# Other column groups for two lone products, a copy between two ReLUs, and unread products in the turn between layers

## The chip, the cores and the metric

The kernel runs on one core of a Trainium2 chip. The metric is the device time of one execution in microseconds (us), as the median of several runs. The engines are called as in the profile: PE is TensorE (PEld its weight loads), DVE is VectorE, ACT is ScalarE, POOL is GpSimd, SP is SyncE. L2047 stands for line 2047 of the kernel before.

## The reference

The input is 1250 rows of 512 values and 40,000 edges, of which the graph layers use weights, sources and destinations as they are, sorted by destination. Three blocks follow each other; the first two read the same normalised rows.

```python
xn = layernorm(x)
for l in range(4):                                  # graph layers, h starts as xn
    m   = relu(h[src] + edge_weight * We[l] + be[l])       # one message an edge
    agg = segment_sum(m, dst, num_segments=1250)
    t   = ((1 + eps[l]) * h + agg) @ W1[l] + b1[l]
    t   = relu(batchnorm(t) * gamma[l] + beta[l])
    h   = relu(t @ W2[l] + b2[l])
x = x + h + linear_attention(xn)                    # 8 heads, elu + 1 feature map
x = x + top1_expert_ffn(layernorm(x))               # 8 experts
```

Nearly all that concerns this change is the line of the messages and the sum over destinations, in layers 1 to 3, and the step from one layer's rows to the next layer's.

## The kernel before, in words

**Steps.** The edges are cut into chunks of 768, six tiles of 128 edges each. In layer 0 every chunk is gathered. In layers 1, 2 and 3 (MIXED) fifteen chunks, the picked ones, are computed in another way, and 38 steps remain. A step is six tiles, one row of 512 values an edge:

- POOL issues six indirect DMAs (`gather`, L963) from the table of rows in memory into one of four slots of `ring`. The gathers of step j wait until the sums of step j-4 are done (`parts_done`), since they overwrite that slot.
- VectorE adds the edge term to each tile (`add_tiles`, L1185) and builds one-hot matrices of 32 destinations a tile (L1167).
- ScalarE takes the ReLU in two halves of three tiles (`relu`, L1800).
- TensorE multiplies each tile by its one-hot (`group_sums`, each product by `mm`, L2047; rows `ring,onehot`). A one-hot has 32 columns, so a product fills a quarter of the array, a column group; the three chunks of a set lie in groups 0 to 2 of one bank of PSUM, and products in different groups run side by side. All products are f32, and each shows as two records in the profile.

**Sets.** Three steps make a set. When its last step is summed, ScalarE copies the bank (`parts_copy`, L1809, `parts<-ps`), TensorE transposes the copy (`fold_set`, L2128) and VectorE adds it to the layer's sums (L1225). The first sum of the next set waits for the copy's semaphore `parts_out`, since the sets of these layers are summed in the same bank one after the other.

**Picked chunks.** Fifteen lists q of ten row tiles stand for them. For each row tile TensorE forms the edges' rows by three bf16 products (`take_rows`, rows `ring,zT` or, for the first list, `ring,first_list`), ScalarE takes the ReLU (`pick_relus`, L1840), and TensorE sums them by destination with a product (`place_rows`, rows `zT,xT`) into a second bank. A table says which of the four column groups each of a list's ten places goes to, and which of them start or end a sum. ScalarE copies the bank (`pick_copy`, L1894), TensorE transposes it (`fold_picked`, L2222), VectorE reduces and adds (L1239, L1240). List 0 is taken at the start of a layer. The others are spread over the steps: `TAKE_STEPS` gives six lists three steps each (of 14) and eight lists two. In a list of two steps, four places stand at the first step's sums and six at the next list step's; of the four, two are set among the sums and two follow behind them, both in group 3, ahead of what else TensorE has in that step.

**The order on an engine.** Every engine's program is written out by hand. For a step of layers 1 to 3 ScalarE has: both halves of the ReLU, work beside (attention, early products of the dense layer), the first three ReLUs of picked rows, the copy of a set that this step ended, `pick_copy`, the later ReLUs of picked rows. TensorE has: the first takes, the sums with the places between them, folds, the later takes, work beside.

**Turn between layers.** The rows of a layer come out of the dense layer as ten row tiles. ScalarE takes the ReLU (`cut_row`, L1858), and TensorE transposes each tile (`columns_of`, L2473), 4 transposes for each, waiting for `row_cut` and from tile 4 on for ScalarE's `begin_sums` (L1864), which empties the bank into the next layer's sums. Behind these transposes TensorE starts the next layer with the takes of list 0: the first six as far as the three banks for takes and their ReLUs allow, then the sums of step 1. On POOL's side the next layer's first 18 tiles are gathered in the order in which the sources' rows are stored, then the rest of the ring.

The lines of the table of column groups and of the wait at the turn, as they stand before:

```python
LANE = [(s % G, s < G, s + G >= SW) for s in range(SW)]
LATER_LANE = [(3, s == 0, False) for s in range(SW - G)] + [(0, True, True), ...
...
g, start, stop = (LANE if q < 1 else LATER_LANE)[s]
...
pe.wait_ge(row_cut, l * NT + max(t + 1, 8))
if t >= 4:
    pe.wait_ge(agg_init, l * (NT - 1) + t - 3)
```

Of the kernel before, what the change touches and what calls it, by code (L numbers as in the profile page):

```python
# [5 lines left out]
def build_gps_block(nc, io, out):  # L6
# [4 lines left out]
    P = 128  # L11
# [40 lines left out]
    MIXED = (1, 2, 3)  # L52
# [72 lines left out]
    def width_of(l):  # L125
        return EVERY - 1 if l in MIXED else G
# [6 lines left out]
    def chunks_of(l, s):  # L133
        if l in MIXED:
            return [c for c in range(s * EVERY + 1, (s + 1) * EVERY) if c not in picked] + ([0] if s == 0 else [])
        return [(s - 1) * G + 1 + i for i in range(G)] if s > 0 else [0]

    NSET = [EVEN if l in MIXED else EVEN + 1 for l in range(L)]
# [3 lines left out]
    def last_step(l, s):  # L142
        return sum(sum(c > 0 for c in chunks_of(l, x)) for x in range(s + 1)) if l in MIXED else s * width_of(l)


    def copies_at(l, j):

        return [s for s in range(NSET[l] - 1) if (1 if s == 0 else last_step(l, s)) == j] if l in MIXED else sets_at(l, j, COPY_BEHIND)

    def sets_at(l, j, behind):  # L150

        return [s for s in range(NSET[l] - 1) if last_step(l, s) + behind == j]

    COPY_BEHIND, FOLD_BEHIND, FLUSH_BEHIND = 1, 2, 3
# [14 lines left out]
    def step_at(l, j):  # L169
        if l not in MIXED or j > AHEAD_STEPS + 1:  # L170
            return j
        return AHEAD_STEPS + 1 if j == AHEAD_STEPS else None
# [32 lines left out]
    TAKE_STEPS = [0, 3, 3, 3, 3, 3, 2, 2, 2, 2, 2, 2, 2, 2, 3]  # L205
# [26 lines left out]
    LANE = [(s % G, s < G, s + G >= SW) for s in range(SW)]  # L232
    LATER_LANE = [(3, s == 0, False) for s in range(SW - G)] + [(0, True, True), (1, True, True), (2, True, True), (3, False, True)]


    def copy_at(j):
        return next((q for q in range(1, NQ) if TAKE_AT[q] + TAKE_STEPS[q] == j), None)
# [113 lines left out]
    with ExitStack() as ctx:  # L351
        def sb(name, shape, dt=f32):
            return ctx.enter_context(nc.sbuf_tensor(name, shape, dt))
# [187 lines left out]
        ident = sb("ident", [P, P])  # L541
# [53 lines left out]
        ps = [ctx.enter_context(nc.psum_tensor(f"ps{i}", [P, 512], f32)) for i in range(8)]  # L595
# [1180 lines left out]
        def _(a):  # L1776
# [16 lines left out]
            def relu(l, j, only=None):  # L1793

                for p, part in enumerate(parts_of(l, j)):
                    if only not in (None, p):
                        continue
                    a.wait_ge(summed, l_sums(l, j) + p + 1)
                    at = rows_of(l, j)[:, part.start:part.stop, :]
                    a.activation(at, at, ACT.Relu).then_inc(relu_done, 1)  # L1800

            def parts_copy(l, s):

                a.wait_ge(parts_done, JB[l] + done(l, last_step(l, s)))

                if SB[l] + s >= 2:
                    a.wait_ge(window_done, SB[l] + s - 1)
                q, b = slice(0, len(chunks_of(l, s)) * WIN), (SB[l] + s) % 2
                a.activation(parts[q, b, :], set_bank(l, s)[q, :], ACT.Copy).then_inc(parts_out, 1)  # L1809
# [86 lines left out]
            def messages(l):  # L1896
                if l in MIXED:
                    first_pieces(l)
                    tiles = tiles_of(l, 0)[0]
                    pick_relus(l, tiles[:TAKES])  # L1900

                    g = [SPARE in group for group in STORED].index(True)
                    a.wait_ge(windows_stored[g], stored(l, STORED[g]))
                if l in MIXED:
                    relu(l, 1)
                    pick_relus(l, tiles[TAKES:FIRST_TAKES])
                    relu(l, 2)
                    pick_relus(l, tiles[FIRST_TAKES:NEXT_TAKES])
                    relu(l, 0)
                    relu(l, AHEAD_STEPS, 0)  # L1910
                    pick_relus(l, tiles[NEXT_TAKES:])
                    relu(l, AHEAD_STEPS, 1)
                    pick_copy(l, 0)
                else:
                    relu(l, 0)
                for j in range(1, NJ[l]):
                    if fine_of(l, j) is not None:
                        beside(l, j)
                        early_copy(l, early_of(l, j - 1))
                        relu_fine(l, j)  # L1920
                        continue
                    if step_at(l, j) is not None:
                        relu(l, step_at(l, j))
                    if l not in MIXED:
                        for s in copies_at(l, j):
                            parts_copy(l, s)
                    beside(l, j)
                    early_copy(l, early_of(l, j - 1))
                    if l in MIXED:
                        first, later = tiles_of(l, j)  # L1930
                        pick_relus(l, first)
                        for s in copies_at(l, j):
                            parts_copy(l, s)
                        if copy_at(j) is not None:
                            pick_copy(l, copy_at(j))
                        pick_relus(l, later)
# [95 lines left out]
            for i in range(NS + 1):  # L2032
# [6 lines left out]
                if i >= 1:  # L2039
                    j = i - 1  # L2040
# [4 lines left out]
        def _(pe):  # L2045
            def mm(o, lhsT, rhs, start, stop):
                return nc.tensor.matmul(o, lhsT, rhs, start=start, stop=stop)  # L2047
# [149 lines left out]
            def place_rows(l, T):  # L2197

                q, s = divmod(T, SW)
                g, start, stop = (LANE if q < 1 else LATER_LANE)[s]  # L2200
                pe.wait_ge(pick_relu, QB[l] * SW + T + 1)
                if s == 0 and QB[l] + q > 0:
                    pe.wait_ge(pick_out, QB[l] + q)
                if T == 0:
                    pe.wait_ge(first_placed, MIXED.index(l) + 1)
                a, m = divmod(s, SW // 2)
                mm(pick_bank[g * WIN:(g + 1) * WIN, :], pick_oh[q % 2][:, a, m * WIN:(m + 1) * WIN], picks[T % NH],
                   start, stop).then_inc(pick_summed, 1)
# [255 lines left out]
            def columns_of(l):  # L2464

                for t in range(NT):
                    r = row_tile(l, t)[1]

                    pe.wait_ge(row_cut, l * NT + max(t + 1, 8))
                    if t >= 4:  # L2470
                        pe.wait_ge(agg_init, l * (NT - 1) + t - 3)
                    for c in range(KD):
                        ins = pe.transpose(turn_bank[t % 4][:, c * P:c * P + r], rowbuf[0:r, t, c * P:(c + 1) * P], ident[0:r, 0:r])  # L2473
                    ins.then_inc(rowT, 1)
# [82 lines left out]
            for i in range(NS + 3):  # L2557
                if 1 <= i <= NS:

                    j = i - 1  # L2560
# [16 lines left out]
                if 2 <= i <= NS + 1:  # L2577

                    j = i - 2
# [6 lines left out]
                if i >= 3:  # L2586

                    j = i - 3
# [26 lines left out]
```

## Time and profile before

| what | value |
|---|---|
| time, median of 3 runs | 1890.06 us (1883.67 to 1891.89) |
| time of the profiled execution | 1908.96 us |
| its span | 1907.2 us |
| TensorE busy | 1540.1 us, 81% |
| VectorE busy | 1175.6 us, 62% |
| GpSimd busy | 1000.7 us, 52% |
| ScalarE busy | 960.6 us, 50% |
| mean granted TensorE clock | 0.911 |

The profile is of one execution, which took longer than any of the three timed ones; durations and gaps are read from it, and the time is compared with the median. The span runs from the first to the last instruction of the profile; 1.8 us of the execution lie around it. Matmuls overlap, so busy times of PE can exceed what a sum of separate products would need, and a busy engine is not by itself the one that sets the time: the chain of waits and the timelines show what ended each wait. "remote" stands where the records do not show which instruction released a wait.

### The profile page before, as it was taken

To read this page: it belongs to the slowest core of one execution; us is meant where nothing else is said; L and a number is where in the kernel's file an instruction comes from. 1 tells how busy PE (TensorE), PEld (TensorE's weight loads), DVE (VectorE), ACT (ScalarE), POOL (GpSimd) and SP (SyncE) were. 2 spreads that over 40 slices of the span, in tenths; PEclk is the share of its full clock that TensorE was granted. 3 is DMA by queue.
4 is the path that set the end of the run, shared out by engine and by line. 5 is a ranking of instruction groups with operands and counts; after the bars stand their busy time and mean duration, and the time that the engine had idled before them with its cause. 6 is when DMAs were issued, how large, how long until landed. Compare 5 with 4: busy or idle time off the path is not lost.

```text
span 1907.2 us, 22242 instructions
## 1 busy us (share of the span) xinstructions
PE 1540.1 (81%) x7080; PEld 652.7 (34%) x7080; DVE 1175.6 (62%) x2385; ACT 960.6 (50%) x1265; POOL 1000.7 (52%) x1037
## 2 busy tenths in 40 slices
PE   2777778776798778898888887998978788997888
PEld 1232233224343323333442222333432223334455
DVE  6657767675656566565573775566565656664644
ACT  3434333342455555666555555666456556664411
POOL 3776665665515566566155566664155666661033
PEclk8798889887898988999998998999989999998989
DMA  7665665565536566666265676565366666673743
GB/s 257 187 179 152 180 185 161 170 188 172 152 103 185 173 212 182 183 188 190 64 210 176 184 203 182 170 194 163 109 212 173 196 188 186 188 210 109 284 126 118
DMA packets 118959, 335.81 MB, mean 176 GB/s; under 512 B 22112, under 2 KB 26292, under 8 KB 118582
## 3 DMA queue, kind: packets, MB, share of 16 engines
q0 software_dynamic: 82416, 268.97, 48.7%
q1 hardware_dynamic: 35014, 62.78, 10.4%
q10 hardware_dynamic: 1408, 2.56, 0.4%
q8 instruction: 63, 1.03, 0.2%
q14 instruction: 58, 0.48, 0.1%
HBM read 316.13 MB, written 19.98 MB: 176 GB/s over the span
## 4 chain that ended last, share of the span: by engine, by line
PE 48%; DVE 17%; another core or an unknown queue 13%; issue 11%; ACT 9%; DMA 1%; DVEq 1%; POOL 0%; ACTq 0%; POOLq 0%
PE ps L2047 44%; DVE ring L1185 9%; ACT ring L1800 5%; ACT zT L1840 2%; PE ps L2128 1%; PE ps L2222 1%; PE ps L2473 1%; DVE aggT L1225 1%; DVEq L1216 1%; DVE ring L1546 1%; DVE onehot L1174 1%; DMA ring<-in_x 1%; PE ps L2575 0%; ACT parts L1809 0%
## 5 line engine op out<-in xcount | busy, mean ns | idle before, releaser
L963 POOL DMA_INDIRECT ring<-x_table,idxT x978 | 955.4, 977 | 732.0 <-issue 272.1
L1185 DVE SCALAR_TENSOR_TENSOR ring<-ps,wT,ring 128x512 f32<-128x512 f32 x894 | 602.0, 741 | 5.4 <-issue 1.3
L1800 ACT ACTIVATE ring<-ring 128x1536 f32<-128x1536 f32 x310 | 448.2, 1481 | 199.0 <-DVE ring L1185 143.7
L2047 PE MATMUL ps<-ring,onehot 128*32 128x512 f32 x1956 | 406.9, 670 | 86.3 <-ACT ring L1800 62.2
L2047 PE MATMUL ps<-ring,zT 128*128 128x512 bf16 x1260 | 321.9, 402 | 54.3 <-issue 29.4
L2047 PE MATMUL ps<-zT,xT 128*32 128x512 f32 (+1 forms) x854 | 319.0, 619 | 54.2 <-issue 36.4
L1840 ACT ACTIVATE zT<-ps 128x512 f32<-128x512 f32 x387 | 219.4, 599 | 227.4 <-remote 104.4
L2047 PEld LDWEIGHTS ps<-ring,zT 128*128 128x128 bf16 x1260 | 123.0, 102 | 230.7 <-issue 89.0
L2047 PE MATMUL ps<-aggT,w 128*128 128x256 f32 (+2 forms) x512 | 156.5, 457 | 11.4 <-DVE aggT L1225 5.8
L2047 PEld LDWEIGHTS ps<-zT,xT 128*32 128x32 f32 (+1 forms) x854 | 66.6, 120 | 241.4 <-issue 181.4
L2047 PEld LDWEIGHTS ps<-ring,onehot 128*32 128x32 f32 x1956 | 72.4, 114 | 202.3 <-ACT ring L1800 97.2
L2047 PE MATMUL ps<-w,zT 128*125 128x512 f32 (+2 forms) x320 | 138.4, 593 | 1.0 <-ACT zT L1958 1.0
L1225 DVE TENSOR_TENSOR aggT<-ps,aggT 128x128 f32 x167 | 48.5, 291 | 128.5 <-PE ps L2128 61.9
L2047 PEld LDWEIGHTS ps<-aggT,w 128*128 128x128 f32 x512 | 101.8, 204 | 66.2 <-issue 43.8
L1254 DVE TENSOR_TENSOR xT<-iota,slot_rel 128x320 f32<-128x320 f32 x45 | 22.0, 488 | 105.8 <-PE ps L2047 52.0
L2047 PEld LDWEIGHTS ps<-w,zT 128*125 128x125 f32 (+2 forms) x320 | 59.8, 188 | 79.6 <-issue 71.4
L1251 DVE BATCH_NORM_STATS2 stats<-ps 128x6 f32<-128x256 f32 (+1 forms) x48 | 24.0, 516 | 94.6 <-PE ps L2047 52.5
L2047 PE MATMUL ps<-ring,xT 128*32 128x512 f32 x126 | 66.8, 613 | 6.8 <-issue 5.1
L1239 DVE TENSOR_REDUCE lg<-ps 128x128 f32<-128x512 f32 x45 | 31.1, 690 | 58.7 <-PE ps L2222 31.5
L2047 PE MATMUL ps<-ring,aggT 128*128 x204 | 62.2, 452 | 3.0 <-ACT aggT L2038 2.8
L1894 ACT ACTIVATE zT<-ps 128x512 f32<-128x512 f32 x45 | 26.9, 597 | 73.1 <-remote 51.3
L1185 DVE SCALAR_TENSOR_TENSOR ring<-we_bc,wT,ring 128x512 f32<-128x512 f32 x84 | 56.8, 745 | 8.8 <-DMA ring<-x_table,idxT 8.5
(343 smaller groups left out, 1447.6 us busy)
## 6 DMA issues: line engine op xcount, KB each, us to landing
ring<-x_table,idxT POOLq DMA_INDIRECT x978
zT<-slot_table SPq DMA_DIRECT2D x42, 280.0 KB
w<-in_L_gnn_W SPq DMA_DIRECT2D x8, 1024.0 KB, 7.9
ring<-in_L_ffn_W SPq DMA_DIRECT2D x16, 512.0 KB, 9.7
x_table<-ring SPq DMA_DIRECT2D x24, 224.0 KB
x_table<-ring SPq DMA_DIRECT2D x9, 256.0 KB
stage<-in_x ACTq DMA_DIRECT2D x9, 256.0 KB
pair_table<-mix SPq DMA_DIRECT2D x9, 256.0 KB
```

What stands on the lines that cost most here:

```text
L963: gp.indirect_dma_start(out=to, out_offset=None, in_=table[:, :], in_offset=bass.IndirectOffsetOnAxis(ap=idx, axis=0)).then_inc(done, 16)
L1174: ins = v.tensor_tensor(onehot[:, k, xs[0]:xs[0] + r, :], iota[:, :].unsqueeze(1).to_broadcast([P, r, WIN]), relT[:, c:c + r, u].unsqueeze ...
L1185: ins = v.scalar_tensor_tensor(out=at[:, x, :], in0=terms[:, :], scalar=wT[:, c, u:u + 1], in1=at[:, x, :], op0=ALU.mult, op1=ALU.add)
L1216: return v.value_load(base_i[0:1, c:c + 1], min_val=0, max_val=N - 1)
L1225: v.tensor_tensor(at, by_tile(ps[2])[:, :, i * WIN:(i + 1) * WIN], at, ALU.add).then_inc(flushed, 1)
L1239: step(v.tensor_reduce(group_sum, pick_fold[:, :].rearrange("p (a g n) -> p a n g", a=KD, g=G), AX.X, ALU.add))
L1251: v.bn_stats(stats[:, e % KD * NH_CUTS + e // KD, :], early_bank(l, e)[:, 0:HCUT[e // KD][1]]).then_inc(h_stats, 1)
L1254: return v.tensor_tensor(pick_oh[q % 2].rearrange("p a (s n) -> p a s n", n=WIN), iota[:, :].unsqueeze(1).unsqueeze(1).to_broadcast([P, 2, ...
L1800: a.activation(at, at, ACT.Relu).then_inc(relu_done, 1)
L1840: a.activation(picks[T % NH], take_bank(l, T)[:, :], ACT.Relu).then_inc(pick_relu, 1)
L1894: a.activation(pick_parts, pick_bank[:, :], ACT.Copy).then_inc(pick_out, 1)
L2047: return nc.tensor.matmul(o, lhsT, rhs, start=start, stop=stop)
```

## The change

Three parts of the program change.

- A list that is taken in two steps gets its own table of column groups, `PAIR_LANE`. The third and fourth place of such a list go to groups 0 and 1 and start the sums there, where they all went to group 3 before; the seventh and eighth now end those sums. The number of products is the same.
- Between the two halves of a step's ReLU ScalarE now copies the set that ended with the step before (`copy_within`). Before, `copies_at` put that copy behind the first ReLUs of picked rows of the set's own last step, and for the first set behind those of step 1. A layer of the three has twelve such copies; the last set's copy stays where it is.
- At each turn between layers TensorE forms 16 products of the identity with itself, 128x128 in f32, ahead of the transposes of row tile 8, and 6 ahead of those of row tile 9. They are written to `ps[0]` and read by nothing. There are three turns.

```diff
-    def copies_at(l, j):
-
-        return [s for s in range(NSET[l] - 1) if (1 if s == 0 else last_step(l, s)) == j] if l in MIXED else sets_at(l, j, COPY_BEHIND)
+    def copy_within(l, j):
+
+        return next((s for s in range(NSET[l] - 1) if l in MIXED and last_step(l, s) + 1 == j), None)
...
+    PAIR_LANE = [(3, True, False), (3, False, False), (0, True, False), (1, True, False), (3, False, False), (3, False, False),
+                 (0, False, True), (1, False, True), (2, True, True), (3, False, True)]
+
+    def lane_of(q, s):
+        return (LANE if q < 1 else PAIR_LANE if TAKE_STEPS[q] == 2 else LATER_LANE)[s]
...
                     if step_at(l, j) is not None:
-                        relu(l, step_at(l, j))
+                        relu(l, step_at(l, j), 0)
+                        if copy_within(l, step_at(l, j)) is not None:
+                            parts_copy(l, copy_within(l, step_at(l, j)))
+                        relu(l, step_at(l, j), 1)
                     if l not in MIXED:
-                        for s in copies_at(l, j):
+                        for s in sets_at(l, j, COPY_BEHIND):
                             parts_copy(l, s)
...
                         pick_relus(l, first)
-                        for s in copies_at(l, j):
-                            parts_copy(l, s)
                         if copy_at(j) is not None:
...
-                g, start, stop = (LANE if q < 1 else LATER_LANE)[s]
+                g, start, stop = lane_of(q, s)
...
+                    for i in range({8: 16, 9: 6}.get(t, 0)):
+                        mm(ps[0][:, 0:P], ident[:, :], ident[:, :], True, True)
                     pe.wait_ge(row_cut, l * NT + max(t + 1, 8))
```

## Rows read from the trace of the kernel before

**Rows 1.** Page, parts 1 and 4: busy time, and engines in the last chain.
```profile
PE 1540.1 (81%) x7080; PEld 652.7 (34%) x7080; DVE 1175.6 (62%) x2385; ACT 960.6 (50%) x1265; POOL 1000.7 (52%) x1037
...
PE 48%; DVE 17%; another core or an unknown queue 13%; issue 11%; ACT 9%; DMA 1%; DVEq 1%; POOL 0%; ACTq 0%; POOLq 0%
```

**Rows 2.** Windows of seven steps in layer 2; columns as in the first line.
```profile
core 0: us, PE busy (x) PEld busy (x) DVE busy (x) ACT busy (x) POOL busy (x), PEclk, DMA share, GB/s
1204.50:1213.80 9.30, 8.88 (x55) 3.21 (x53) 5.75 (x11) 5.65 (x8) 5.68 (x6) 1.00 0.67 204
1213.80:1223.20 9.40, 9.40 (x40) 3.35 (x38) 6.36 (x12) 6.83 (x10) 5.78 (x7) 1.00 0.60 170
...
sum 65.20, PE 63.77 PEld 24.40 DVE 41.75 ACT 43.07 POOL 40.31; mean PE 9.11 PEld 3.49 DVE 5.96 ACT 6.15 POOL 5.76
```

**Rows 3.** Timeline, POOL: start, duration, what, [idle before <- what ended it].
```profile
1229.45 0.95 POOL L963 DMA_INDIRECT ring<-x_table,idxT  x1 [0.30 <-issue]
1232.45 1.19 POOL L963 DMA_INDIRECT ring<-x_table,idxT  x1 [2.06 <-PE ps L2047]
...
1241.80 0.94 POOL L963 DMA_INDIRECT ring<-x_table,idxT  x1 [1.90 <-PE ps L2047]
...
1269.71 1.20 POOL L963 DMA_INDIRECT ring<-x_table,idxT  x1 [2.06 <-remote]
...
1287.81 0.94 POOL L963 DMA_INDIRECT ring<-x_table,idxT  x1 [3.14 <-PE ps L2047]
```

**Rows 4.** Timeline, PE, one round of two steps in layer 2.
```profile
1220.57 0.59 PE L2047 MATMUL ps<-zT,xT 128*32 128x512 f32 x1
...
1221.43 1.88 PE L2047 MATMUL ps<-zT,xT 128*32 128x512 f32 x4
...
1223.24 0.66 PE L2222 MATMUL ps<-ident,zT 128*128 128x128 f32 x4
...
1229.94 0.59 PE L2047 MATMUL ps<-ring,onehot 128*32 128x512 f32 x1
```

**Rows 5.** Timeline, all engines, around a copy in layer 3.
```profile
1465.27 4.04 DVE L1185 SCALAR_TENSOR_TENSOR ring<-ps,wT,ring 128x512 f32<-128x512 f32 x6
...
1465.60 0.60 PE L2047 MATMUL ps<-ring,onehot 128*32 128x512 f32 x3
...
1467.13 0.95 POOL L963 DMA_INDIRECT ring<-x_table,idxT  x1 [0.30 <-issue]
...
1469.40 0.59 ACT L1809 ACTIVATE parts<-ps 96x512 f32<-96x512 f32 x1 [2.86 <-remote]
...
1469.90 2.85 ACT L1800 ACTIVATE ring<-ring 128x1536 f32<-128x1536 f32 x2
1470.15 0.94 POOL L963 DMA_INDIRECT ring<-x_table,idxT  x1 [2.08 <-remote]
...
1471.47 0.59 PE L2047 MATMUL ps<-zT,xT 128*32 128x512 f32 x1 [2.73 <-issue]
```

**Rows 6.** What ended ScalarE's idle time before L1809: us, times.
```profile
  remote: 43.7, 17
```

**Rows 7.** Timeline, turn from layer 1 to layer 2.
```profile
989.49 2.73 PE L2473 MATMUL ps<-ident,xT 125*128 125x125 f32 x12 [1.00 <-issue]
...
992.02 2.34 PE L2047 MATMUL ps<-ring,first_list 128*128 128x512 bf16 x9
...
999.40 0.60 ACT L1840 ACTIVATE zT<-ps 128x512 f32<-128x512 f32 x1 [3.52 <-remote]
...
1000.93 0.95 POOL L963 DMA_INDIRECT ring<-x_table,idxT  x1 [0.30 <-issue]
...
1003.60 0.60 ACT L1840 ACTIVATE zT<-ps 128x512 f32<-128x512 f32 x1 [3.60 <-remote]
...
1006.92 3.20 PE L2047 MATMUL ps<-ring,onehot 128*32 128x512 f32 x12
```

**Rows 8.** Timeline, PE: four f32 products of 128 columns.
```profile
708.80 1.16 PE L2047 MATMUL ps<-kvblk,mix 128*128 128x128 f32 x8
```

**Rows 9.** Window in that turn; columns as in rows 2.
```profile
1000.00:1005.00 5.00, 2.21 (x5) 0.56 (x6) 4.93 (x11) 1.25 (x3) 1.57 (x2) 0.50 0.57 166
```

## The prediction

> **What bounds the kernel now.** I read the page first [rows 1]: TensorE is busy 81% of the span and has 48% of the chain that ended last, so it looks like the bound. 13% of that chain is put down to "another core or an unknown queue", on a kernel that has one core: waits whose releaser the records do not show.
>
> Then the windows over seven steps of the second half of layer 2 [rows 2]. TensorE is busy 9.11 us of 9.31 in the mean. Its instructions alternate (55 and 40 in the first two), and yet every step is as long as the next. The POOL timeline shows what keeps that time [rows 3]: gathers go out 1.25 us apart (0.95 and 0.30 idle) in batches of six, and batches begin at 1232.45 and 1241.80, 9.35 us apart; the seven windows, cut at the batches, are all 9.30 or 9.40 long [rows 2].
>
> The timeline of one round shows why [rows 4]. The sums of the second step are recorded until 1230.53 (1229.94 + 0.59), the last gather of the batch ends at 1230.40, and the next batch, which waits for these sums, starts at 1232.45. In the first half of layer 3 it is plainer [rows 5]: the sums are recorded until 1466.20, the batch's last gather ends at 1468.08, and the copy that waits for the sums starts only at 1469.40, with ScalarE idle for 2.86 us before it. So a release by TensorE that falls into the later part of a batch reaches the others about 1.3 us after its last gather.
>
> A release that comes through earlier lets POOL run on: twelve gathers from 1269.71, and the next batch at 1287.81 [rows 3], 18.1 us for two steps. So a step costs 9.3 us, or 9.05 in such a pair, and TensorE's work inside it is not what sets either.
>
> **The change part by part.** *Lone places.* Eight of the fifteen lists are taken in two steps, which makes 24 rounds in three layers. In each, the two places behind the sums of the first step now go to column groups 0 and 1 in place of both to 3. They are four records from 1221.43, and the fold follows at 1223.24 [rows 4]: 1.81 us one behind the other. The place before them stood beside three sums, each in its own group, and its two records took from 1220.57 to 1221.43, 0.86. Two places side by side should take as much, so each round frees some 0.86 us of TensorE (half of four records 0.43 apart): 24 x 0.86 = 20.6 us if all of it counts, 0 if the batches keep their time, since the sums of the second step would be recorded until 1229.7 and still be released behind 1230.40. Some will now come through before that and turn two batches into one of twelve: 18.6 to 18.1, 0.5 us a round, at most 12. I take half of that, -6.
>
> The windows' 9.11 us of 9.31 [rows 2] would put the whole 20.6 on the path and the time at about 1871. The Trainium skill (Perfetto Trace Analysis, Identifying the Most-Contended Engine) holds that TensorE's busy share is no good measure of how close it is to its limit. By that the 98% prove nothing, and the trace agrees: the batches keep their time while the count of instructions goes from 55 to 40.
>
> *The copy.* Twelve copies a layer move from behind the first ReLUs of the picked rows of a set's last step to between the two ReLU halves of the next step. ScalarE sat idle for 43.7 us in 17 waits before such copies, with no releaser in the records [rows 6]. In four places a layer (before steps 7, 10, 13 and 35) the next ReLU stands right behind the copy, as in [rows 5]: copy 1469.40, ReLU 1469.90, sums 1471.47. VectorE had the first half ready at 1465.27 + 2.02 = 1467.29, so that half would be done at about 1468.7, the copy at 1469.99, and TensorE could begin at 1470.0 and not at 1471.47: 1.5 us, times 12 is 18. But the next batch started at 1470.15 whatever ScalarE does, and the release behind these sums falls into it; none of it counts if the batch holds it back.
>
> The cost: at the first step of a set TensorE waits for the copy ahead of its first sum. At steps 18, 24, 26, 32 and 4, where TensorE waits for ScalarE, a copy stands newly on that way, and queued behind it is the second half of the ReLU, for which TensorE's other three sums wait. Copy to ReLU is 0.50 us (1469.40 to 1469.90) [rows 5]; 15 x 0.5 = 7.5 us. Its cover is the late release: in [rows 4] the sums end at 1230.53 and could end 0.5 later and still be ahead of it. Without that cover the 7.5 count. At steps 15, 21 and 29 TensorE's own work or the waiting ReLUs of picked rows are later than the copy. The gain bounds this part at -18, the cost at +7.5; as both are covered by the same thing I take -1.
>
> *The unread products.* 22 products per turn from layer to layer, three turns, ahead of the transposes of the last two row tiles. I looked for the idle time that they would fill and found none: the transposes of the last three tiles are twelve records in 2.73 us with no gap between them, and the idle 1.00 us lies ahead of the first [rows 7]. So they push the last two tiles back. One such product is two records; four take 1.16 us [rows 8], 0.29 each, so 6.4 us a turn at full pace. But the transposes run slower there, 0.21 us a record [rows 7] where these need 0.14; at that pace it is 44 x 0.21 = 9.2 us. Three turns: 19 to 28 us if nothing covers them.
>
> Their cover is again the gathers. The first three takes are recorded from 992.02 to 994.36, yet the first two of their ReLUs, for which the next takes wait, run at 999.40 and 1003.60, around the end of a run of sixteen gathers (the last from 1000.93) [rows 7]. Takes recorded 6.4 to 9.2 us later, until 1000.8 to 1003.6, are still there by 1003.60. Without the cover the full price counts. VectorE waits for the last transposes too, with one one-hot and the messages of the second step behind it; these are needed only after the first sums, at 1006.92 before. What the products can give back is the clock: in 1000 to 1005 the granted clock is 0.50, the lower level, with TensorE 2.21 us busy [rows 9], and the twelve records of the first sums take 3.20 us [rows 7] against some 1.7 at full clock [rows 4]: at most 1.5 a turn, -4.5 in all. I take +1 a turn, +3, because the fourth to sixth takes come one by one behind those ReLUs.
>
> The Trainium skill speaks against this part: in TensorE's queue weight loads may be pulled ahead, but products stay in program order (TensorE: Matmul & The Clock Gate, Part 2). By that rule nothing passes the unread products, and the third rival's 1902 to 1911 would be the time unless the wait behind is longer. The trace agrees as far as it goes: the takes are recorded right behind the transposes [rows 7].
>
> **The sum.** -6 - 1 + 3 = -4 us on the profiled execution's 1908.96, so 1905. That execution is 18.9 us (1.0%) above the median of the runs, 1890.06; I take the difference over to the median: 1886 us, no change that can be told, since a measurement of this kernel can tell about 0.5% (9.5 us, so below 1880.6 or above 1899.5).
>
> **Rivals.** *TensorE sets the pace after all.* For it speaks its busy time of 98% [rows 2]; against it the equal batches at unequal work. Then the 20.6 us count in full: 1890 - 21 - 1 + 3, 1871 us.
> *The early ReLU counts.* The idle time at the copies is real [rows 6]; if the earlier sums of steps 7, 10, 13 and 35 are released before the hold sets in, 12 to 18 us come off beside the 6: about 1868.
> *The products lie on the way.* Against the forecast's sign: the transposes had no gap [rows 7], so the price stands, and it decides as soon as a take is released by its own end and not by the end of the gathers. With the low price, 1890 + 19 - 7 = 1902; with the high one 1911.
> *The change does nothing where it says so*: the copy moves but the set's next sum still waits for it, and the places overlap in records alone. That is the forecast's own region, 1882 to 1895.
>
> **How the numbers follow.** No telling difference 0.56, with 1880.6 to 1899.5; TensorE's pace 0.22 and early ReLU 0.08, together 0.30 for faster; the products 0.14 for slower. The range leaves out the deepest part of the gains and most of the slower case: 1866 to 1899. The likeliest case's own range is 1881 to 1896.
>
> **What would show it.** Right: batches still 9.3 us apart or in pairs of 18 in the second half of a layer; the two places behind the first step's sums in about 1 us and TensorE idle longer ahead of the second step; ScalarE's copy between two halves and its idle before copies smaller; the first ReLU of a layer at about the same distance from the last gather of its run. Wrong: batches 8.9 us apart (TensorE's pace), pairs well under 18 us (early ReLU), or the last begin of the row tiles and the first sums of a layer 5 us later, against the gathers' end (the products). If the late releases stem from TensorE itself being slow while gathers run, all that shortens its work counts, and the forecast is too high.

## The result

The changed kernel is slower by 0.6%: 1907.7 us against 1896.32, medians of 19 runs each, ratio 1.006 with a 95% interval of 1.0036 to 1.0085. A second comparison, with the kernel before at 1931.08, gave 1.0088 (1.0054 to 1.0122). The forecast was no change that can be told, at 1886. In kind, the rival "the products lie on the way" is what happened. It reckoned with +12 to +21 us; that 1907.7 lies inside its 1902 to 1911 is in part luck, since the kernel before stands at 1896.32 here and not at 1890.06.

A ratio leaves out runs more than 1.5% above the shortest of their kernel, and since one very short run of the kernel before (1867.04 beside e1 to e4, 1911.04 beside e5 to e8) throws out many of its others and makes those ratios too high, the difference of the means of all runs below 2100 us stands beside each ratio. It has its own 95% interval; for the change it is +11.4 (± 4.2) us.

### The profile after

The page's part 1 (busy time) and part 4 (engines in the last chain) of the changed kernel:

```profile
PE 1544.1 (81%) x7212; PEld 670.8 (35%) x7212; DVE 1174.9 (62%) x2385; ACT 960.8 (50%) x1265; POOL 996.8 (52%) x1037
...
PE 49%; DVE 13%; another core or an unknown queue 13%; issue 11%; ACT 10%; POOL 1%; DVEq 1%; DMA 1%; ACTq 0%; POOLq 0%
```

Against [rows 1] there are 132 records more, two for each of the 66 products, and nothing else in these lines says that time was lost.

Windows of five steps in the second half of layer 2, cut at the batches of gathers (columns as in [rows 2]):

```profile
1212.44:1221.75 9.31, 8.71 (x48) 3.44 (x48) 5.87 (x11) 6.56 (x9) 5.67 (x6) 1.00 0.72 202
...
sum 46.84, PE 44.93 PEld 17.93 DVE 29.66 ACT 31.12 POOL 28.85; mean PE 8.99 PEld 3.59 DVE 5.93 ACT 6.22 POOL 5.77
```

A step takes 46.84 / 5 = 9.37 us, as before (9.31 in [rows 2]).

The lone places, in the timeline of PE:

```profile
1229.03 1.46 PE L2055 MATMUL ps<-ring,onehot 128*32 128x512 f32 x6
1230.32 1.03 PE L2055 MATMUL ps<-zT,xT 128*32 128x512 f32 x4
...
1231.66 0.60 PE L2230 MATMUL ps<-ident,zT 128*128 128x128 f32 x4
```

The four records of two places take 1.03 us where [rows 4] have 1.88: they run side by side.

What ended ScalarE's idle time before the copy (L1816 now; us, times):

```profile
  remote: 7.5, 5
  PE ps L2055: 4.6, 4
```

[rows 6] had 43.7 in 17, so most of the wait before the copy is gone.

The turn into layer 2, PE's timeline, then ScalarE's, then POOL's:

```profile
978.22 5.85 PE L2055 MATMUL ps<-ident 128*128 128x128 f32 x32
983.91 0.59 PE L2484 MATMUL ps<-ident,xT 125*128 125x125 f32 x4
984.34 1.24 PE L2055 MATMUL ps<-ident 128*128 128x128 f32 x9
986.72 0.48 PE L2055 MATMUL ps<-ident 128*128 128x128 f32 x2 [1.13 <-issue]
988.11 0.27 PE L2055 MATMUL ps<-ident 128*128 128x128 f32 x1 [0.91 <-issue]
989.52 0.47 PE L2484 MATMUL ps<-ident,xT 125*128 125x125 f32 x1 [1.14 <-issue]
...
992.32 0.47 PE L2484 MATMUL ps<-ident,xT 125*128 125x125 f32 x1 [0.34 <-issue]
992.58 5.89 PE L2055 MATMUL ps<-ring,first_list 128*128 128x512 bf16 x18
998.68 1.06 PE L2055 MATMUL ps<-ring,onehot 128*32 128x512 f32 x6 [0.21 <-ACT ring L1807]
```

```profile
994.10 0.60 ACT L1847 ACTIVATE zT<-ps 128x512 f32<-128x512 f32 x1 [0.39 <-PE ps L2055]
995.38 0.60 ACT L1847 ACTIVATE zT<-ps 128x512 f32<-128x512 f32 x1 [0.68 <-PE ps L2055]
996.57 0.60 ACT L1847 ACTIVATE zT<-ps 128x512 f32<-128x512 f32 x1 [0.59 <-PE ps L2055]
997.06 2.85 ACT L1807 ACTIVATE ring<-ring 128x1536 f32<-128x1536 f32 x2
```

```profile
988.82 0.95 POOL L970 DMA_INDIRECT ring<-x_table,idxT  x1 [0.30 <-issue]
1001.83 0.94 POOL L970 DMA_INDIRECT ring<-x_table,idxT  x1 [12.07 <-PE ps L2055]
```

The first 32 product records take 5.85 us and the next nine 1.24. From 986.7 on the last three and the four transposes behind them come 0.7 or 1.4 us apart, with "issue" ahead of them: they wait for nothing that the profile shows. The granted clock is not the reason, since it was 0.95 from 985 to 990, where they had begun to:

```profile
985.00:990.00 5.00, 1.80 (x9) 1.02 (x8) 0.00 (x0) 0.00 (x0) 3.78 (x4) 0.95 0.78 230
```

The turn's 40 transposes last 22.0 us (970.78 to 992.79) where they had lasted 9.3. The last gather of the run of sixteen ends at 989.77. In [rows 7] the first two picked ReLUs stood ahead of and close behind the end of the gathers; now all three stand 4 to 7 us behind it.

Layers shift against each other between executions, so I measure a turn from ScalarE's ReLU of the first row tile to the first gather of step 5, which waits for the first step's sums. In the mean of the three turns that is 53.7 us before and 57.1 after, 3.4 us more. The sums run faster at that point: 998.68 to 1001.02 (999.96 + 1.06) for twelve records, 2.34 us where [rows 7] have 3.20, at a granted clock of 1.00 (998.60 to 1001.10) where the kernel before had 0.60 (1006.90 to 1010.20). That these 0.9 us come from the products is not shown: e13 below, which has none, takes 2.35 us for the same sums, at 1.00 as well.

### The profile page after: what moved, and what is told of

Same layout as the page of the kernel before. It is cut to its first block, busy times and chain, and to the rows that moved or that the text cites. A ratio compares the mean times of both kernels' runs of the same rounds, so it can differ in the third digit from the quotient of the medians.

```text
span 1908.3 us, 22506 instructions
## 1 busy us (share of the span) xinstructions
PE 1544.1 (81%) x7212; PEld 670.8 (35%) x7212; DVE 1174.9 (62%) x2385; ACT 960.8 (50%) x1265; POOL 996.8 (52%) x1037
## 4 chain that ended last, share of the span: by engine, by line
PE 49%; DVE 13%; another core or an unknown queue 13%; issue 11%; ACT 10%; POOL 1%; DVEq 1%; DMA 1%; ACTq 0%; POOLq 0%
PE ps L2055 45%; DVE ring L1192 7%; ACT ring L1807 6%; ACT zT L1847 2%; PE ps L2136 1%; PE ps L2230 1%; PE ps L2484 1%; DVE aggT L1232 1%; POOL ring L970 1%; ACT parts L1816 1%; DVEq L1223 1%; DVE ring L1553 1%; DMA ring<-in_x 1%; DVE onehot L1181 0%
## 5 line engine op out<-in xcount | busy, mean ns | idle before, releaser
L2055 PE MATMUL ps<-ring,onehot 128*32 128x512 f32 x1956 | 401.9, 673 | 91.4 <-ACT ring L1807 58.7
L2055 PE MATMUL ps<-ring,zT 128*128 128x512 bf16 x1260 | 325.5, 403 | 76.7 <-issue 40.3
L2055 PE MATMUL ps<-zT,xT 128*32 128x512 f32 (+1 forms) x854 | 312.9, 625 | 41.0 <-ACT ring L1807 13.7
L1246 DVE TENSOR_REDUCE lg<-ps 128x128 f32<-128x512 f32 x45 | 31.1, 690 | 55.7 <-PE ps L2230 31.7
L1192 DVE SCALAR_TENSOR_TENSOR ring<-we_bc,wT,ring 128x512 f32<-128x512 f32 x84 | 56.9, 746 | 8.3 <-DMA ring<-x_table,idxT 8.1
```

The lines of the kernel that those rows point to most:

```text
L1192: ins = v.scalar_tensor_tensor(out=at[:, x, :], in0=terms[:, :], scalar=wT[:, c, u:u + 1], in1=at[:, x, :], op0=ALU.mult, op1=ALU.add)
L1246: step(v.tensor_reduce(group_sum, pick_fold[:, :].rearrange("p (a g n) -> p a n g", a=KD, g=G), AX.X, ALU.add))
```

## The experiments

All eighteen in one table. "Turn" is the distance just named. Differences are of means, us. In e13, e14 and e16 the six gathers of step 4 stand behind the first step's sums too and are part of the turn.

| run | median, before's | ratio (95%) | difference | turn |
|---|---|---|---|---|
| before | | | | 53.7 |
| changed | 1907.7, 1896.3 | 1.0060 (1.0036 to 1.0085) | +11.4 ± 4.2 | 57.1 |
| e1 products alone | 1914.2, 1899.4 | 1.0162 (1.0089 to 1.0234) | +17.3 ± 5.3 | 56.6 |
| e2 no products | 1898.6, 1899.4 | 1.0064 (1.0018 to 1.0111) | +0.7 ± 5.3 | 53.5 |
| e3 groups alone | 1897.3, 1899.4 | 1.0061 (1.0014 to 1.0108) | +0.9 ± 5.3 | 52.6 |
| e4 copies alone | 1895.8, 1899.4 | 1.0066 (1.0004 to 1.0128) | -0.4 ± 6.2 | 52.9 |
| e5 products behind | 1948.8, 1938.2 | 1.0127 (1.0045 to 1.0208) | +14.9 ± 7.6 | 57.9 |
| e6 half of them | 1936.2, 1938.2 | 1.0043 (0.9995 to 1.0092) | +2.2 ± 6.9 | 55.7 |
| e7 32 columns | 1940.3, 1938.2 | 1.0049 (1.0001 to 1.0097) | +5.2 ± 7.2 | 57.4 |
| e8 in idle time | 1953.7, 1938.2 | 1.0159 (1.0073 to 1.0244) | +20.1 ± 9.2 | 58.7 |
| e9 one product a take | 1890.0, 1899.5 | 0.9936 (0.9899 to 0.9972) | -10.7 ± 6.4 | 49.0 |
| e10 narrow places | 1903.8, 1899.5 | 1.0016 (0.9979 to 1.0054) | +7.1 ± 7.1 | 51.8 |
| e11 half the places | 1889.3, 1899.5 | 0.9953 (0.9924 to 0.9981) | -9.0 ± 3.8 | 54.2 |
| e12 sums first | 1889.3, 1899.5 | 0.9974 (0.9943 to 1.0006) | -6.8 ± 5.4 | 48.0 |
| e13 hold | 1896.2, 1897.3 | 1.0004 (0.9970 to 1.0037) | -0.9 ± 5.5 | 52.1 |
| e14 hold, changed | 1904.6, 1897.3 | 1.0068 (1.0038 to 1.0097) | +7.6 ± 5.2 | 56.0 |
| e15 sums first, no products | 1894.3, 1897.3 | 1.0009 (0.9976 to 1.0042) | -2.9 ± 5.9 | 49.9 |
| e16 hold, sums first | 1900.5, 1897.3 | 1.0017 (0.9976 to 1.0057) | +3.0 ± 6.6 | 50.1 |
| e17 sums first again | 1922.3, 1931.1 | 0.9969 (0.9934 to 1.0005) | -5.2 ± 6.1 | 47.5 |
| e18 changed again | 1945.9, 1931.1 | 1.0088 (1.0054 to 1.0122) | +15.7 ± 3.8 | 56.9 |

### Which part costs: e1 to e4

e1 is the last hunk of the diff alone, e3 the table of groups alone, e4 the copies alone, e2 the groups and the copies together:

```diff
 # e1
+for i in range({8: 16, 9: 6}.get(t, 0)):
+    mm(ps[0][:, 0:P], ident[:, :], ident[:, :], True, True)
 # e3
-g, start, stop = (LANE if q < 1 else LATER_LANE)[s]
+g, start, stop = lane_of(q, s)
 # e4
-relu(l, step_at(l, j))
+relu(l, step_at(l, j), 0)
+if copy_within(l, step_at(l, j)) is not None:
+    parts_copy(l, copy_within(l, step_at(l, j)))
+relu(l, step_at(l, j), 1)
```

> Only the 22 unread products a turn. Theory of the products: they carry the whole loss; the first ReLU of a layer's messages comes 4 to 6 us later against the end of the sixteen gathers, as in the changed kernel, and the time is 10 to 17 us above the kernel before (ratio 1.005 to 1.009). Theory of the copies: the loss sits in the copies, so this is within 4 us of the kernel before (0.998 to 1.002).

> The change without the 22 products. Theory of the products: 0 to 8 us faster than the kernel before (ratio 0.996 to 1.000), and the turn is as before. Theory of the copies: 8 to 15 us slower (1.004 to 1.008).

> Only the column groups of the lone places. Theory of the products: 0 to 8 us faster (ratio 0.996 to 1.000), as the gathers keep the time of a step. If TensorE sets the pace of a step after all: 15 to 20 us faster (0.989 to 0.992). Theory of the copies: no difference from the first.

> Only the place of the twelve copies a layer. Theory of the products: within 4 us of the kernel before (0.998 to 1.002), and ScalarE's idle time before copies is smaller. Theory of the copies: the second half of the ReLU and TensorE's wait for the copy cost 8 to 15 us (1.004 to 1.008).

The products alone cost as much as the whole change (the two intervals overlap); the rest costs and brings nothing that can be told. That rules out the theory of the copies and, in e3, TensorE's pace. A turn that was left alone scatters, from 50.1 to 53.9 us within e3, so differences of less than some 2 us between means of three turns say little. Two of the nil results are worth a look. In e4 ScalarE's idle time before the copies falls as it does in the changed kernel; the kernel before, then e4:

```profile
  remote: 43.7, 17
  PE ps L2047: 13.3, 12
  issue: 2.7, 2
```

```profile
  remote: 7.2, 5
  PE ps L2048: 4.6, 4
```

Nearly 48 us of idle time (43.7 + 13.3 + 2.7 in the kernel before, 7.2 + 4.6 here) went from before this line, and the time did not move: it was slack. ScalarE's busy time did not change either (960.6 and 960.9 us), so it idles ahead of other lines now.

In e3 the batches of gathers show what the groups do. I cut POOL's rows into batches where it is idle for over 1 us, behind the first 60 us of each of the three layers. In the kernel before, a lone batch of six is 9.31 us from the next in the median and a pair of twelve 18.08. The six kernels with the new groups (changed, e2, e3, e14, e15, e18) have 24 to 27 pairs, the twelve with the old groups and all their places as before have 21 to 24. So some four more pairs come about, at 2 x 9.31 - 18.08 = 0.54 us each, 2 us. That is too small for the time to show.

### What in the products costs: e5 to e8

```diff
 # e5: behind the loop over the row tiles
+for i in range(22):
+    mm(ps[0][:, 0:P], ident[:, :], ident[:, :], True, True)
 # e6
+for i in range({8: 8, 9: 3}.get(t, 0)):
 # e7
+    mm(ps[0][:, 0:WIN], ident[:, :], ident[:, 0:WIN], True, True)
 # e8
+for i in range({4: 16, 5: 6}.get(t, 0)):
```

> Only the 22 products a turn, but behind the transposes of the last row tile and ahead of the first takes. Theory of the takes: what hurts is that TensorE comes later to the takes of the next layer, so it costs 10 to 17 us as with the products ahead (ratio 1.005 to 1.009). Theory of the transposes: what hurts is that ScalarE and VectorE wait for the last two tiles' transposes, so it costs 0 to 4 us (1.000 to 1.002).

> Only products, 8 and 3 in place of 16 and 6, where the change has them. If the price goes by the time that TensorE spends: half, 5 to 9 us (1.003 to 1.005). If the gathers cover a first part of it: 0 to 3 us (1.000 to 1.0015).

> Only products, 16 and 6, each with 32 columns in place of 128. If the price goes by the time of the columns: a quarter, 0 to 5 us (1.000 to 1.0025), and the first ReLU of a layer stands within 2 us of before. If it goes by the number of instructions (the twelve late records in the changed kernel came one by one, 1.4 us apart): 10 to 17 us (1.005 to 1.009).

> Only products, 16 ahead of row tile 4's and 6 ahead of row tile 5's wait, where TensorE is idle for about 3 us a turn in the kernel before. If only the last tiles' place makes them dear: 0 to 5 us (1.000 to 1.0025). If any product ahead of the takes costs its time: 10 to 17 us (1.005 to 1.009).

e5: the place behind the transposes is as dear, so it is not ScalarE's and VectorE's wait for the transposes but TensorE's own order that counts. e8: the idle time ahead of row tile 4 is no refuge; by the turn (58.7) it is at least as dear as the other places. e6: half of the products shift the turn by 2.0 us, 6 in three turns; the time leaves it between half and nothing. e7 is not settled by its time (its interval holds both answers), but the turn is plain: with a quarter of the columns it is 57.4, no better than with all. The rows of PE in e7's turn into layer 2 show why:

```profile
987.98 6.88 PE L2047 MATMUL ps<-ident 128*128 128x32 f32 x32
...
995.53 2.40 PE L2047 MATMUL ps<-ident 128*128 128x32 f32 x11
998.60 0.21 PE L2047 MATMUL ps<-ident 128*128 128x32 f32 x1 [0.67 <-issue]
...
1000.73 0.37 PE L2475 MATMUL ps<-ident,xT 125*128 125x125 f32 x1 [0.96 <-issue]
```

The narrow products take 6.88 us for the same 32 records, at a granted clock of 0.50 (987.98 to 994.90) where the wide ones took 5.85 at 0.62 (978.20 to 984.00). A quarter of the columns is no cheaper: here TensorE pays by the instruction, not by the column.

### What makes TensorE slow there: e9, e13, e14

The kernel before is slow in the same place: its first two picked ReLUs stand 4.20 us apart (999.40 and 1003.60 in [rows 7]), three products at 1.40. I had read these as held until the gathers end. The pace is not the same everywhere: the first three stand 4.23 and 2.82 us apart in the turn into layer 1, and 2.17 and 0.49 in the turn into layer 3. e9 takes two of three products from each of the first three takes (their lower pieces are left out):

```diff
-for a in range(SPLIT):
+n = 1 if q == 0 and s < TAKES else SPLIT
+for a in range(n):
...
```

> The kernel before, with one bf16 product in place of three for each of the first three takes of a layer (it leaves out the two lower pieces of these rows). Theory of the pace: in the later part of the turn's gathers TensorE gets through one product in about 1.4 us (in the kernel before the ReLUs of the first two takes stand at 999.40 and 1003.60, three products apart), so six products less bring the first ReLU of the messages 3 to 5 us forward against the end of the gathers, and the time falls by 9 to 15 us (ratio 0.992 to 0.995). Theory of the hold: these releases wait for the end of the gathers whatever TensorE does, so the first ReLU stays within 1 us and the time within 4 us (0.998 to 1.002).

ScalarE's and POOL's timelines of e9, turn into layer 2:

```profile
987.84 0.60 ACT L1840 ACTIVATE zT<-ps 128x512 f32<-128x512 f32 x1 [0.71 <-issue]
989.27 0.60 ACT L1840 ACTIVATE zT<-ps 128x512 f32<-128x512 f32 x1 [0.84 <-remote]
991.37 0.60 ACT L1840 ACTIVATE zT<-ps 128x512 f32<-128x512 f32 x1 [1.50 <-PE ps L2047]
991.87 2.85 ACT L1800 ACTIVATE ring<-ring 128x1536 f32<-128x1536 f32 x2
```

```profile
993.27 0.95 POOL L963 DMA_INDIRECT ring<-x_table,idxT  x1 [0.30 <-issue]
997.72 0.94 POOL L963 DMA_INDIRECT ring<-x_table,idxT  x1 [3.50 <-PE ps L2047]
```

One product apart is now 1.43 us, and 2.10 for the next one. The ReLU of the messages starts at 991.87, ahead of the end of the gathers at 994.22. So nothing is held until that end; the takes' products come through slowly, and fewer of them come through sooner. The time falls by 10.7 us, as that theory had it.

e13 and e14 leave TensorE's program alone and take six gathers out of that stretch, in the kernel before and in the changed one:

```diff
 held = l in MIXED and j == RING[l]
+if held:
+    gp.wait_ge(parts_done, JB[l] + done(l, 1))
```

> The kernel before, with the six gathers of a layer's fourth step held back until the first step's sums are done, so that the turn's run of gathers ends 7.5 us earlier (ten in place of sixteen). If running gathers slow TensorE: the first two takes' ReLUs stand within 2 us of each other and not 4.2, and the first ReLU of the messages comes 4 to 7 us earlier against the first row tile; the time moves by -10 to +5 us, since six gathers now start later. If the slow pace is TensorE's own (its clock, its program): the takes' ReLUs stay 4.2 us apart and the time rises by 5 to 15 us.

> The changed kernel with the same hold. If running gathers slow TensorE: the unread products and the last transposes no longer come one by one, the 40 transposes of a turn with the products between them take 16 to 18 us in place of 22, and the time is 5 to 15 us under the changed kernel's, at most 8 us above the kernel before. If the pace is TensorE's own: 22 us as in the changed kernel, and 10 us or more above the kernel before.

ScalarE's timeline of e13, with the last gather of the shortened run ending at 988.70:

```profile
990.40 0.68 ACT L1866 ACTIVATE aggT<-ps,eps 128x500 f32<-128x500 f32 x1 [2.15 <-remote]
990.98 1.56 ACT L1842 ACTIVATE zT<-ps 128x512 f32<-128x512 f32 x3
992.41 2.88 ACT L1802 ACTIVATE ring<-ring 128x1536 f32<-128x1536 f32 x2
```

The three picked ReLUs stand in one row, back to back, and in the mean of the three turns the first ReLU of the messages comes 40.3 us behind the first row tile in place of 48.2. PE's timeline of e14, where the products are all there:

```profile
978.57 6.22 PE L2057 MATMUL ps<-ident 128*128 128x128 f32 x32
984.62 0.59 PE L2486 MATMUL ps<-ident,xT 125*128 125x125 f32 x4
985.05 1.51 PE L2057 MATMUL ps<-ident 128*128 128x128 f32 x12
986.40 0.59 PE L2486 MATMUL ps<-ident,xT 125*128 125x125 f32 x4
986.82 4.05 PE L2057 MATMUL ps<-ring,first_list 128*128 128x512 bf16 x18
```

The last twelve records take 1.51 us and the transposes of a turn 15.9 (971.14 to 986.99), where the changed kernel has 22.0. With six gathers fewer the slow stretch is gone, so it hangs on the gathers. The hold itself brings nothing (e13); the six gathers still have to run, behind the sums.

But the slow stretch is not what makes the products dear. With the hold and without it they cost the same: e14's turn is 3.9 us longer than e13's (56.0 and 52.1), where the changed kernel's is 3.4 longer than the one before, and e14 takes 8.6 ± 5.8 us more than e13. I had expected e14 to be 5 to 15 us under the changed kernel; against the kernel before it is +7.6 ± 5.2 where the changed one is +11.4 ± 4.2, which is no difference that can be told. In e13 the 40 transposes last 9.3 us (977.21 to 986.52), so the products add 6.5 us to them, and part of that is covered. They cost because the takes stand behind them in TensorE's order. What in a gather slows TensorE stays open.

### Does the same set the steps: e10, e11

```diff
 # e10
+w = D if q < 1 else WIN
-mm(pick_bank[g * WIN:(g + 1) * WIN, :], pick_oh[q % 2][:, a, m * WIN:(m + 1) * WIN], picks[T % NH],
+mm(pick_bank[g * WIN:(g + 1) * WIN, 0:w], pick_oh[q % 2][:, a, m * WIN:(m + 1) * WIN], picks[T % NH][:, 0:w],
    start, stop).then_inc(pick_summed, 1)
 # e11
+if q > 0 and s in (2, 3, 6, 7, 8):
+    return
...
```

> All places of lists 1 to 14 with 32 columns in place of 512 (the sums of these rows come out incomplete). If TensorE's time sets a step: 420 products at some 0.4 to 0.8 us less, of which a third stand alone, 40 us faster or more (0.98 and below). If the gathers keep the time of a step: 0 to 12 us faster (0.994 to 1.000). If the number of TensorE's instructions sets it: no difference.

> Half of the places of lists 1 to 14 left out (third, fourth, seventh to ninth of ten; the sums of these rows are missing): 210 products less, 420 records. If TensorE's time or its number of instructions sets a step: 40 us faster or more (0.98 and below). If the gathers keep the time of a step: 0 to 12 us faster (0.994 to 1.000).

e10 forms 32 of the 512 columns of these places and e11 leaves out half of the places, so their sums lack those values. The page's part 1 of e10 and of e11:

```profile
PE 1482.6 (78%) x7080; PEld 652.2 (34%) x7080; DVE 1174.1 (62%) x2385; ACT 957.0 (51%) x1265; POOL 1002.5 (53%) x1037
```

```profile
PE 1499.4 (79%) x6660; PEld 640.2 (34%) x6660; DVE 1173.9 (62%) x2385; ACT 960.5 (51%) x1265; POOL 1000.5 (53%) x1037
```

e10 takes 57 us of busy time from TensorE and is not faster; e11 takes 41 and 420 records and is 9 us faster. Both keep lone batches at 9.35 us and pairs at 18.10 and 18.07 and only have more pairs (31 and 28, by the count above). So the gathers keep the time of a step, and TensorE's work decides at most which batches pair. The five pairs more of e11 are worth some 3 us; where the rest of its 9 us comes from was not traced.

### An order that keeps the sums out of the queue's end: e12, e15 to e17

If TensorE has only so many products while the gathers run, those that gathers wait for should come first. e12 sets the first step's ReLU and sums ahead of the first takes:

```diff
 # TensorE
+pe.wait_ge(flushed, l * (NC + 1) + 3)
+group_sums(l, 1)
 for T in tiles[:FIRST_TAKES]:
...
     take_rows(l, T)
-pe.wait_ge(flushed, l * (NC + 1) + 3)
-group_sums(l, 1)
 # ScalarE
-pick_relus(l, tiles[:TAKES])
...
 relu(l, 1)
+pick_relus(l, tiles[:TAKES])
```

> The kernel before, with the first messages' ReLU and sums of a layer ahead of the first three picked ReLUs on ScalarE and ahead of the first six takes on TensorE. Theory of the pace: the sums stand first in TensorE's slow stretch and the gathers that wait for them start 3 to 6 us earlier a turn, 6 to 15 us faster (0.992 to 0.997). If the takes behind them become the later way: no difference, or up to 10 us slower (1.000 to 1.005).

> e12 (first sums ahead of the first takes) with the lone places' groups and the copies' place of the change, without the unread products. If the gathers keep the time of a step: as e12, 5 to 12 us under the kernel before (0.993 to 0.9975). If the copies' place gains once the turn is shorter: 15 us or more under it (0.992 and below).

> e12 with the hold of e13. If running gathers slow TensorE: the twelve records of the first sums are no longer spread over the gathers, the next gathers start 2 us or more earlier than in e12 against the first row tile, but six more of them stand behind that point; -20 to 0 us (0.989 to 1.000). If not: 0 to 10 us slower than e12.

> e12 once more. If TensorE's slow stretch under the gathers is what the turn costs: 5 to 12 us under the kernel before (0.993 to 0.9975). If e12 was scatter: within 4 us (0.998 to 1.002).

> The changed kernel once more, on the same chip as e17: 7 to 16 us above the kernel before (1.0035 to 1.0085) and 12 us or more above e17, if the cause holds; if only this chip's state made the difference, within 5 us of e17.

The turn falls from 53.7 to 48.0 and 47.5. The time falls by 6.8 and 5.2 us; each interval of the ratio reaches 1 by a hair (1.0006, 1.0005), the two together do not: 0.9972 in the mean, half width 0.0032 over the square root of two, 0.9949 to 0.9995. So this order beats both kernels by a little; against the changed one, on one chip, it is 1924.5 to 1945.4 in the means. About 17 us a run were won at the turns (3 x 5.9) and 6 are left; where the rest is lost was not tried, and the late takes are only a guess. With the change's groups and copies (e15) or the hold (e16) the gain is no longer to be seen, where 5 to 12 and 0 to 20 us were expected. e18 holds what was expected of it: the changed kernel is slower by 15.7 us there.

## Why the prediction was wrong

**What bounds the steps: right.** The median lone batch stayed at 9.31 to 9.36 us and the median pair at 18.07 to 18.19 in every kernel of the groups of runs in which the kernel before takes 1896 to 1900 us (9.41 to 9.44 and 18.26 to 18.39 where it takes 1931 to 1938), whatever TensorE had to do; e3, e10 and e11 put TensorE's pace, with its chance of 0.22, aside. 57 us less of TensorE's busy time in e10 brought nothing.

**Lone places: right in kind, -6 for some -2.** Four records in 1.03 us, some four more pairs. The time of e3, +0.9 ± 5.3, can't tell the two apart.

**The copy: nothing, as forecast.** -1 was set, -0.4 ± 6.2 measured, which leaves out both bounds, -18 and +7.5. The 48 us of idle time were slack. A small gain and a small cost that cancel are not ruled out.

**The unread products: wrong, and this is the step that failed.** I set +1 us a turn because "takes recorded 6.4 to 9.2 us later, until 1000.8 to 1003.6, are still there by 1003.60", that is because the gathers' end would hold the takes' ReLUs anyhow. That cover is not there. In [rows 7] the first of these ReLUs, at 999.40, already stands ahead of the start of the last gather, at 1000.93. In e9 all three run before the gathers end. They came as TensorE got through the takes, slowly while the gathers ran, and what looked like a hold was a queue that had not yet emptied. So what stands ahead of the takes in TensorE's order delays them, behind the transposes as well (e5). The products cost +3.4 us a turn by the profile, 10 in three turns, and 11 to 17 in the times (+17.3 ± 5.3 alone, in e1); the term should have read +10 to +17 in place of +3.

The price before cover was about right: 41 of the 44 records came at 0.14 to 0.18 us, and with the hold the products add 6.5 us to the transposes (e14 against e13), where 6.4 was reckoned at full pace. The slow last records, 0.7 to 1.4 us apart, were not foreseen, but the turn pays 3.9 us without them too. The prediction named the condition for the rival (a take released by its own end) and the doubt (TensorE itself slow while gathers run) and weighed both too low.

The Trainium skill's rule on products in program order (TensorE: Matmul & The Clock Gate, Part 2) spoke for this rival; the trace agrees, since the takes start at 992.58, behind the last unread product and the transposes.

**The clock.** At most 1.5 us a turn were reckoned to come back; the sums took 0.9 us less, but so they did without products in e13.

**The total.** -4 on 1890 was forecast; with the products at +10 to +17 and the places at -2 the same sum gives +7 to +14, and +11.4 was measured. This is no independent check, as the products' term is now taken from these runs. In e1 the turns explain 8.7 us (3 x 2.9) of 17.3. The rest shows late: in layer 3 the distance from the first row tile's ReLU to the end is 554.7 to 558.0 us in every kernel with 22 products and no hold, and 536 to 551 in the others, of which the turn explains 3.4. Which later batch loses it differs from run to run and stays open.

## What to carry to other kernels

Before calling a wait "held by" something that ends near it, look whether any release comes ahead of that end, and take instructions away ahead of it: if the releases come sooner, as in e9, it is a queue that is being worked off, and every instruction added ahead costs. Idle time of an engine is no free room when others wait for what stands behind it in the same order; the first thing to do is to put the instructions that others wait for at the front. And 48 us of an engine's idle time before one line can vanish without a trace in the total when something else sets the step.

## What the runs showed of the hardware

In the later part of a run of sixteen gathers by GpSimd, TensorE's products came through slowly. The ReLUs behind the takes stood 4.20 us apart for three bf16 products of 512 columns (before), and 1.43 and 2.10 for one (e9). In the changed kernel the last f32 product records of 128 columns and the transposes behind them came 0.7 or 1.4 us apart (from 986.7 on, with a granted clock of 0.95 from 985 to 990), and so did the last product record of 32 columns and the transposes behind it in e7. With six gathers held back twelve of these records took 1.51 us (e14). In the early part of a run none of this shows: in e8 the 44 product records took 3.74 and 1.51 us (991.56 to 997.08) while gathers went out from 988.53 on.

Whether the products or only the passing on of their ends is slow, the records do not show: in the kernel before nine products of the takes are recorded until 994.36, and their ReLUs run at 999.40 and later. The loading of instructions moved little in that stretch, three packets from 975 to 1000 in the changed kernel, 0.5% of the DMA engines' time; that alone does not rule it out.

The Trainium skill (SBUF — State Buffer, SBUF: two separate sides) holds that the engines' ports and the DMA's ports in SBUF can't contend with each other. Here the gathers slow TensorE, by whatever way; e13 and e14 show the effect, and as no run shows the place, they neither bear that sentence out nor contradict it.

Of the kernels that leave out work (e9 to e11), e10 alone was not faster. Its mean granted clock is lower, 0.893 in its profile and 0.878 to 0.894 in its runs, against 0.902 to 0.917 in the runs of the kernel before beside it; its 57 us less of busy time are counted at that clock.
